# Another order of work in the first node stage of a four-layer graph network

## What was changed

The root of block n-1 (and of the second norm that goes with it) is taken at the start of ScalarE's step n and not late in step n-1; the reciprocal and the shift follow in the middle of VectorE's step n. ScalarE makes its two groups of C2 ahead of C1 and not behind. TensorE transposes C2 at the end of a step, of block n-4, and not at the start of the next. VectorE's part of C2 is no longer the first thing of its step but follows the shift, and uses scale and shift instead of mean and scale. The statistics of F are counted one step earlier. In `combine`, and in `Norm.stats` of other stages, two additions become one over two columns; `combine` no longer makes the mean.

```diff
--- before.py
+++ after.py
@@ -251,6 +251,7 @@
             def __init__(self, name, c, P, G):
                 self.st = sb(f"{name}_st", [P, G, 6], c=c)
                 self.w = sb(f"{name}_w", [P, 6, G], c=c)
+                self.both = sb(f"{name}_both", [P, G, 2], c=c)
                 self.mean = sb(f"{name}_mean", [P, G], c=c)
                 self.rstd = sb(f"{name}_rstd", [P, G], c=c)
                 self.var_ready, self.root_ready = sem(f"{name}_var_ready"), sem(f"{name}_root_ready")
@@ -262,14 +263,13 @@
                     me.done(v.bn_stats(st[0:P, g, :], X(g)))
                 me.settle()
 
-                me.done(v.tensor_tensor(w[0:P, 0, 0:G], st[0:P, 0:G, 1], st[0:P, 0:G, 4], ALU.add))
                 me.done(v.tensor_tensor(w[0:P, 1, 0:G], st[0:P, 0:G, 1], st[0:P, 0:G, 4], ALU.subtract))
-                me.done(v.tensor_tensor(w[0:P, 2, 0:G], st[0:P, 0:G, 2], st[0:P, 0:G, 5], ALU.add))
+                me.done(v.tensor_tensor(self.both[0:P, 0:G, :], st[0:P, 0:G, 1:3], st[0:P, 0:G, 4:6], ALU.add))
                 me.settle()
-                me.done(v.tensor_scalar(mean, w[0:P, 0, 0:G], 0.5, None, ALU.mult))
                 me.done(v.tensor_tensor(w[0:P, 3, 0:G], w[0:P, 1, 0:G], w[0:P, 1, 0:G], ALU.mult))
+                me.done(v.tensor_scalar(mean, self.both[0:P, 0:G, 0], 0.5, None, ALU.mult))
                 me.settle()
-                v.scalar_tensor_tensor(w[0:P, 4, 0:G], w[0:P, 3, 0:G], D / 4.0, w[0:P, 2, 0:G],
+                v.scalar_tensor_tensor(w[0:P, 4, 0:G], w[0:P, 3, 0:G], D / 4.0, self.both[0:P, 0:G, 1],
                                        ALU.mult, ALU.add).then_inc(self.var_ready, 1)
 
             def spread(self, what, P, G):
@@ -1191,16 +1191,14 @@
                 st, w = T.st, T.w
                 me.settle()
                 for P, a, z in parts(at):
-                    me.done(v.tensor_tensor(w[0:P, 0, a:z], st[0:P, a:z, 1], st[0:P, a:z, 4], ALU.add))
                     me.done(v.tensor_tensor(w[0:P, 1, a:z], st[0:P, a:z, 1], st[0:P, a:z, 4], ALU.subtract))
-                    me.done(v.tensor_tensor(w[0:P, 2, a:z], st[0:P, a:z, 2], st[0:P, a:z, 5], ALU.add))
+                    me.done(v.tensor_tensor(T.both[0:P, a:z, :], st[0:P, a:z, 1:3], st[0:P, a:z, 4:6], ALU.add))
                 me.settle()
                 for P, a, z in parts(at):
-                    me.done(v.tensor_scalar(T.mean[0:P, a:z], w[0:P, 0, a:z], 0.5, None, ALU.mult))
                     me.done(v.tensor_tensor(w[0:P, 3, a:z], w[0:P, 1, a:z], w[0:P, 1, a:z], ALU.mult))
                 me.settle()
                 for P, a, z in parts(at):
-                    last = v.scalar_tensor_tensor(w[0:P, 4, a:z], w[0:P, 3, a:z], D / 4.0, w[0:P, 2, a:z], ALU.mult, ALU.add)
+                    last = v.scalar_tensor_tensor(w[0:P, 4, a:z], w[0:P, 3, a:z], D / 4.0, T.both[0:P, a:z, 1], ALU.mult, ALU.add)
                 last.then_inc(s_var, 1)
 
             def over_row(what, P, a, G):
@@ -1275,6 +1273,13 @@
                         last.then_inc(s_h, 1)
 
                     def step(at):
+                        o = at.back(1)
+                        if parts(o):
+                            ready(act, s_var, o)
+                            w = norm[o.pair()].w
+                            for P, a, z in parts(o):
+                                last = act.activation(w[0:P, 5, a:z], w[0:P, 4, a:z], ACT.Sqrt, bias=eps_col[0:P, :], scale=1.0 / D)
+                            last.then_inc(s_root, 1)
                         o = at.back(LAG + 2)
                         if is_item(o, NB):
                             turned(o, pT2, H2, ACT.Relu, s_t2, s_f, s_h2)
@@ -1291,31 +1296,24 @@
                                 last = act.activation(F[o.slot][:, g0:g0 + n, 0:P], pF[:, h, 0:n * P].rearrange("p (g n) -> p g n", g=n), ACT.Relu,
                                                       bias=cols[:, B_NODE:B_NODE + 1])
                             last.then_inc(s_fr, 1)
-                        if parts(at):
-                            ready(act, s_var, at)
-                            w = norm[at.pair()].w
-                            for P, a, z in parts(at):
-                                last = act.activation(w[0:P, 5, a:z], w[0:P, 4, a:z], ACT.Sqrt, bias=eps_col[0:P, :], scale=1.0 / D)
-                            last.then_inc(s_root, 1)
                         o = at.back(1)
-                        if is_item(o, NB):
-                            P, G = shape(o)
-                            k = o.pair()
-                            ready(act, s_m, o)
-                            free(act, s_t1, o, 2)
-                            for g in range(G):
-                                last = act.activation(C1[k][0:P, g, :], X[o.slot][0:P, g, :], ACT.Relu, bias=shift[k][0:P, g:g + 1], scale=norm[k].rstd[0:P, g:g + 1])
-                            last.then_inc(s_c1, 1)
+                        T = o.pair()
                         b = at.back(LAG + 1)
                         if is_item(b, NB):
                             P, G = shape(b)
-                            T = o.pair()
                             ready(act, s_m, o)
                             free(act, s_t2, b, 2)
                             for g in range(G - ACT_G, G):
                                 last = act.activation(C2[b.pair()][0:P, g, :], X2[b.slot][0:P, g, :], ACT.Identity, bias=shift[T][0:P, NG + g:NG + g + 1],
                                                       scale=norm[T].rstd[0:P, NG + g:NG + g + 1])
                             last.then_inc(s_c2a, 1)
+                        if is_item(o, NB):
+                            P, G = shape(o)
+                            ready(act, s_m, o)
+                            free(act, s_t1, o, 2)
+                            for g in range(G):
+                                last = act.activation(C1[T][0:P, g, :], X[o.slot][0:P, g, :], ACT.Relu, bias=shift[T][0:P, g:g + 1], scale=norm[T].rstd[0:P, g:g + 1])
+                            last.then_inc(s_c1, 1)
                         o = at.back(LAG + 3)
                         if is_item(o, NB):
                             P, G = shape(o)
@@ -1340,9 +1338,6 @@
                         last.then_inc(s_t, 1)
 
                     def step(at):
-                        o = at.back(LAG + 2)
-                        if is_item(o, NB):
-                            turn(o, C2, pT2, s_c2, s_h2, s_t2)
                         o = at.back(2)
                         if is_item(o, NB):
                             turn(o, C1, pT1, s_c1, s_h1, s_t1)
@@ -1367,6 +1362,9 @@
                                     last = pe.matmul(pZ[0:P, h, g * D:(g + 1) * D], H1[o.pair()][:, g0 + g, 0:P], WsT[:, :], start=False, stop=True,
                                                      skip_group_check=True)
                             last.then_inc(s_z, 1)
+                        o = at.back(LAG + 1)
+                        if is_item(o, NB):
+                            turn(o, C2, pT2, s_c2, s_h2, s_t2)
                     pipeline(pe, NB, LAG + 2, step)
 
                 @block.vector
@@ -1376,15 +1374,6 @@
                         v.memset(H1[k][D:D + 1, :, :], 1.0).then_inc(s_one, 1)
 
                     def step(at):
-                        b = at.back(LAG + 1)
-                        if is_item(b, NB):
-                            P, G = shape(b)
-                            T = norm[at.back(1).pair()]
-                            free(v, s_t2, b, 2)
-                            for g in range(G - ACT_G):
-                                last = v.tensor_scalar(C2[b.pair()][0:P, g, :], X2[b.slot][0:P, g, :], T.mean[0:P, NG + g:NG + g + 1], T.rstd[0:P, NG + g:NG + g + 1],
-                                                       ALU.subtract, ALU.mult)
-                            last.then_inc(s_c2, 1)
                         o = at.back(3)
                         if is_item(o, NB):
                             P, G = shape(o)
@@ -1402,12 +1391,35 @@
                         if is_item(at, NB):
                             P, G = shape(at)
                             landed(v, s_x, at)
-                            free(v, s_c1, at, 2)
                             for g in range(G):
                                 me.done(v.bn_stats(norm[at.pair()].st[0:P, g, :], X[at.slot][0:P, g, :]))
+                        o = at.back(1)
+                        b = at.back(LAG + 1)
+                        T = norm[o.pair()]
+                        if parts(o):
+                            ready(v, s_root, o)
+                            if is_item(o, NB):
+                                free(v, s_c1, o, 2)
+                            if is_item(b, NB):
+                                free(v, s_c2, b, 2)
+                                free(v, s_c2a, b, 2)
+                            for P, a, z in parts(o):
+                                me.done(v.reciprocal(T.rstd[0:P, a:z], T.w[0:P, 5, a:z]))
```

(30 more changed lines are left out.)

## The program it belongs to

```python
def _layernorm(x, axis=-1, eps=1e-05):
    m = jnp.mean(x, axis=axis, keepdims=True)
    v = jnp.var(x, axis=axis, keepdims=True)
    return (x - m) / jnp.sqrt(v + eps)
...
h = jnp.maximum(_layernorm(x), 0.0)
x = x + _L1_gnn_ref(h, ...)    # relu(h @ Ws.T + bs + agg @ Wn.T + bn)
h = jnp.maximum(_layernorm(x), 0.0)
x = x + _L2_gnn_ref(h, ...)    # first of it: relu(h @ W_node + b_node), then a batch norm over all nodes
```

## The kernel as it stood

| | |
|---|---|
| median of 3 executions | 4177.87 us (4155.1 to 4182.03) |
| profiled execution | 4151.91 us, span 4150.2 us |
| busy, share of the span: PE / DVE / ACT / POOL | 77% / 73% / 39% / 58% |
| transposes of the node stages (L1339), first and last start | 1257.0 and 2273.0 us |

### One profiled run, no edit

The page is one execution under the profiler, slowest core; times in us unless marked ns, Lnnn a source line. Parts: engine busy times, 40 slices in busy tenths (PEclk is TensorE's granted clock), DMA queues, the critical chain, the costliest instruction groups (busy, mean ns, idle before and its releaser), DMA issues. The chain is left out here.

```text
span 4150.2 us, 72920 instructions
## 1 busy us (share of the span) xinstructions
PE 3210.3 (77%) x18155; PEld 2570.4 (62%) x18155; DVE 3031.2 (73%) x11409; ACT 1602.0 (39%) x3321; POOL 2408.8 (58%) x1828
## 2 busy tenths in 40 slices
PE   6668888849986777777777688888799947877654
PEld 1357777736665555556555455655699947777553
DVE  8868888848876777777776667767577758886554
ACT  0012222214546767776765344444200036664000
POOL 3688877868767777222222433333177765552887
PEclk9878888867877888888887678777655568887555
DMA  9546566663326666555554678777433322221221
GB/s 326 140 101 123 115 121 117 120 57 78 79 58 178 182 179 184 165 161 159 165 162 123 181 225 231 233 228 224 119 83 82 81 78 74 73 74 34 61 58 45
DMA packets 588162, 547.11 MB, mean 132 GB/s; under 512 B 431720, under 2 KB 477558, under 8 KB 587251
## 3 DMA queue, kind: packets, MB, share of 16 engines
q1 hardware_dynamic: 377425, 383.32, 33.3%
q0 software_dynamic: 185600, 85.32, 12.2%
q10 hardware_dynamic: 24994, 77.00, 5.6%
HBM read 334.92 MB, written 249.89 MB: 141 GB/s over the span
## 5 line engine op out<-in xcount | busy, mean ns | idle before, releaser
L1263 POOL DMA_INDIRECT edge_rows<-x_table,dst_i x200 | 242.1, 1211 | 488.0 <-SPq L1235 411.6
L1339 PE MATMUL n_pt<-ident,n_c 128*96 128x128 f32 x1566 | 304.2, 377 | 236.2 <-issue 160.1
L1506 POOL DMA_INDIRECT l_x<-x_table,l_idx x200 | 245.8, 1229 | 409.2 <-issue 377.9
L531 POOL DMA_INDIRECT x_table<-l_tot,l_to x200 | 404.7, 2024 | 100.2 <-issue 57.4
L1339 PEld LDWEIGHTS n_pt<-ident,n_c 128*96 128x96 f32 x1566 | 267.1, 181 | 262.8 <-issue 244.6
L626 PEld LDWEIGHTS l_plook<-deg_h,l_hot 128*125 128x125 f16 x3200 | 317.5, 152 | 82.7 <-issue 82.4
L1506 POOL DMA_INDIRECT l_x<-out_dram,l_idx x200 | 250.6, 1253 | 183.0 <-issue 175.3
L1845 POOL DMA_INDIRECT out_dram<-edge_rows,end_i x200 | 264.5, 1322 | 152.7 <-issue 144.7
L626 PE MATMUL l_plook<-deg_h,l_hot 128*125 128x196 f16 x3200 | 326.6, 270 | 34.2 <-DVE l_sq L751 21.9
L513 POOL DMA_INDIRECT l_x<-in_x_dram,dst_i x200 | 251.2, 1256 | 138.3 <-DMA l_x<-in_x_dram,dst_i 73.6
L945 POOL DMA_INDIRECT out_dram<-l3b_o,l3b_idx x200 | 254.1, 1271 | 116.9 <-DVE l3b_o L2085 66.6
(11 more groups left out here) (293 smaller groups left out, 8672.3 us busy)
## 6 DMA issues: line engine op xcount, KB each, us to landing
n_x<-x_table SPq DMA_DIRECT2D x194, 384.0 KB, 3.1
x_table<-in_x_dram SPq DMA_DIRECT2D x16, 2343.8 KB
n_ag<-agg_table SPq DMA_DIRECT2D x97, 384.0 KB, 4.4
x_table<-n_x SPq DMA_DIRECT2D x97, 384.0 KB, 4.7
f_table<-n_f ACTq DMA_DIRECT2D x97, 384.0 KB, 3.0
n_ft<-f_table SPq DMA_DIRECT2D x97, 384.0 KB
out_dram<-n_x SPq DMA_DIRECT2D x97, 384.0 KB, 5.5
agg_table<-zeros ACTq DMA_DIRECT2D x48, 768.0 KB
```

What stands on the lines that cost most here:

```text
L531: pool.indirect_dma_start(x1, bass.IndirectOffsetOnAxis(ap=to[g % R][:, u:u + 1], axis=0), TOT[g % R][:, u, :], None, compute_op=ALU.add). ...
L1263: pool.indirect_dma_start(U[:, t, 0:D], None, x2, bass.IndirectOffsetOnAxis(ap=dst_i[:, t:t + 1], axis=0)).then_inc(s_xd, 16)
L1339: last = pe.transpose(p[:, g // 4, (g % 4) * P:(g % 4 + 1) * P], C[at.pair()][0:P, g, :], ident[0:P, 0:P])
L1506: pool.indirect_dma_start(X[at.slot][:, u, :], None, table, bass.IndirectOffsetOnAxis(ap=idx[at.slot][:, u:u + 1], axis=0)).then_inc(s_gat ...
```

## Measured

Run time went down by 5.1%.

The changed kernel takes 3958.0 us (median of 4, 3946.2 to 3963.9); the kernel before, with one more run beside it, 4179.95 us. The ratio is 0.9487 (95% interval 0.946 to 0.9514), by which some 214 us are gained (the medians lie 222 us apart): faster, as forecast, but by twice the 105 us forecast, and outside the range.

What follows compares the result with a forecast made beforehand. A ring between ScalarE and TensorE, 10.62 us a step, was to lose 1.5 us of transposes, counted as 1.1, and 0.2 us of root; over 98 blocks about 105 us, giving 4073 us, 4035 to 4125 in 8 of 10 cases.

Steps and rivals of the forecast that it cites:

- the ring of waits between ScalarE and TensorE: First node stage: ScalarE's C1 and C2, TensorE's transposes and products for F, then eviction and root set the step, 10.62 us around.
- no full engine: First node stage: no engine is full in steps of 10.3 us; TensorE, ScalarE and VectorE each wait 2.2 to 2.3 us.
- half of the 16 transposes: TensorE's transposes of C2 move into the time ScalarE makes C1; half of 3.07 us, about 1.5 us a step, goes.
- 0.2 us for the root: The root moves into ScalarE's wait for the transposes, taking an estimated 0.2 us of 1.35 us out of the step.
- The step that failed: First node stage, time left around after the change: 3.77 + 1.53 + 2.46 + 0.17 + 1.15, or 9.1 us.
- The deduction: Of the 1.5 us saved on the transposes only 1.1 us is counted, as some new short waits are expected.
- TensorE's own 8.35 us a step: TensorE's work alone, 10.62 - 2.27 us a step in the first node stage: close, but it does not take over.
- its 2.2 us wait for the root: VectorE in the first node stage gives up this wait and stays under 8.2 us a step.
- The other side: Reciprocal and shift come too late for ScalarE's C2 and C1, adding over 1.5 us per block; slower by over 1%: 0.05.
- the operation less in other stages: Stages other than the first node stage: the saved operation is counted as nothing.

## Afterwards

### Why the prediction was right in direction and too small in size

**Main cause.** The kernel became 5% faster because ScalarE makes its two groups of C2 (the result of the second norm) ahead of C1 (that of the first), and TensorE transposes C2 at the end of its step and not at the start of the next. With these two moves alone, and nothing else of the change, the kernel took 3968.9 us against 4164.0 (ratio 0.9531), and the first node stage 812.9 us, as with the whole change (813.3; before 1016.0). They act twice. They take the transposes of C2 out of the ring of waits between ScalarE and TensorE, and they shorten TensorE's idle time ahead of the transposes from 2.3 to 1.3 us a step (1.1 with the whole change), with which the granted clock stayed at 1.00, where before it had fallen to 0.50 in most steps (mean 0.85).

**What bounds the stage.** The prediction said that a ring sets the step, and no full engine: ScalarE makes C1 and C2, TensorE transposes them and multiplies for F (the node projection, from the transposed C2), ScalarE evicts F and makes the next. That held: the ring after, 8.20 us in the trace, is the step of 8.16 us.

**What leaves the ring.** The prediction took out half of the 16 transposes, 1.5 us, and 0.2 us for the root. For the first there is a run at full clock in the old order, the kernel before with eight useless transposes (the filler) in TensorE's idle time of each step: its 9.52 us a step stand against 8.16 us with the new order, 1.4 us a step, or 129 us of the stage (942.4 to 813.3). That this lies so near 1.5 is in part luck: in the filler kernel the 16 transposes took 1.92 us, so that half of them is 1.0, and 0.3 us is TensorE's wait for the copy of H2 (the transposed C2), which the new order all but removes. The second came to nothing beside the two moves: with the root where it had been, the stage took as long (812.9 and 813.3 us). The 0.2 us left ScalarE's way from the eviction to C2 (1.36 to 1.16 us), but with the root moved the copy of H2 stands behind it, and the products for F began 1.15 us after the transposes and not 0.96. With root, norm and the fewer operations changed and the two moves put back, the kernel gained 0.2% (ratio 0.9978), 9 us, where 0.2 us a step would have been 20.

**The step that failed.** What was left of the ring, "3.77 + 1.53 + 2.46 + 0.17 + 1.15, or 9.1 us", took TensorE's terms from a step in which its clock was down: it was at 0.50 for about 3 us of the transposes and products. The eight transposes came to 1.15 us in place of 1.53 and the products for F to 1.95 in place of 2.46; these two make 0.9 us a step, nearly the whole gap between 9.1 and 8.2. About 0.1 of it is not the clock: the 3.07 us of the 16 transposes overlap the products by 0.2 us, so that with them the terms add up to 10.8 and not to the 10.62 of the step, and half of that went into the 1.53. The profile before showed the sign: a median of 421 ns for a transpose whose shortest took 244, and a granted clock of 0.85 in a stage on a single core. That it is the clock, and not the place of the instructions, the filler showed: with the old order kept, it held the clock at 1.00 and brought the kernel from 4164.0 to 4091.8 us (ratio 0.9825), the stage from 1016.0 to 942.4. In the other direction, 1.4 us more of ScalarE's work in the changed kernel let TensorE's idle time grow to 2.0 us a step; the clock fell again in 48 of 65 steps (mean 0.82), and the step grew by 2.4 us, not 1.4.

So the 203 us of the stage are about 74 us of clock (1016.0 to 942.4) and 129 us of order, in this order of counting.

**The deduction.** The prediction counted 1.1 us of the 1.5, for new short waits, as TensorE's own 8.35 us a step came so close to the ring. Those 8.35 us hung on the same clock: at 1.00 TensorE was busy 341.7 us in 49 steps, 7.0 us each. New waits in the ring hardly came: TensorE idled 3.9 us in 49 steps ahead of the products for F, and ScalarE's wait for the transposes fell to 2.4 us. This is the smaller part of the miss: 0.4 us over 98 blocks is 39 us. The two misses, 0.9 and 0.4 us, come to 1.0 us in the mean step (2.1 us gained, 1.1 forecast), as the step that the terms were read from was 0.3 us longer than the mean one (10.62 and 10.3 us).

**VectorE.** That it gives up its 2.2 us wait for the root and does not take over held (366.8 us busy in 49 steps, 7.5 us a step). But the wait was a result of the ring and no cost of its own: with the two moves alone, root and reciprocal where they had been, it vanished too, and with the two moves put back VectorE idled 2.1 us a step for F in its place.

**The other side.** The strongest way to a slower kernel was that the reciprocal and the shift, now behind the statistics, come too late for ScalarE. They do not: the shift is done at 1702.88 in a step in which ScalarE, held up by the products for F, begins C2 at 1704.89.

**The other stages.** The prediction counted the operation less in other stages as nothing. In the profiles the first transposes of the node stage start at 1255.0 to 1257.0 us in the three kernels with the old statistics and at 1261.9 to 1265.7 in the three with the new ones, 5 to 11 us later. With one profiled execution of each, it is not shown that the new statistics cost this; a gain they did not bring.

### What to carry to other kernels

Ahead of a sum, look at the granted clock inside the step, not only at its mean: durations taken where it is at half are those of the old schedule, and a change that shortens TensorE's idle time may shorten TensorE's instructions as well. On such a ring put the work that the next engine needs late in its turn behind the work that it needs first, and the work that only a later step needs into the other engine's idle time. A few useless transposes in the idle time are a cheap test of how much the clock costs.

### What the runs showed of the hardware that was not expected

The clock fell and rose again within single steps of 10 us. In the kernel before, from 1300 to 2000 us, the trace has a fall to 0.50 in 56 of 67 steps. In 47 of the 56 it came while TensorE still stood idle, as in this step:

```profile
1724.00:1725.00 1.00, 0.00 (x0) 0.00 (x0) 0.97 (x3) 0.88 (x3) 0.00 (x0) 0.79 0.00 0
1725.00:1726.00 1.00, 0.88 (x4) 0.84 (x5) 1.00 (x7) 0.00 (x0) 0.00 (x0) 0.50 0.00 0
```

In the other nine it came as TensorE's work began or up to 1.0 us into it: in one, after an idle time of 2.2 us and 1.0 us of transposes at full speed, the clock stood at 0.50 from 1902.1 to 1905.4, while TensorE was busy without a break. With 1.4 us more of ScalarE's work in the changed kernel, 27 of 48 falls came after the work had begun. 0.50 and 1.00 are the two levels of 1.2 and 2.4 GHz. In the kernels in which TensorE's idle time a step was 1.1 to 1.4 us the clock was 1.00 throughout the 400 us looked at; with 2.0 to 2.3 us it fell in most steps, and its mean was 0.82 to 0.85. What decides in which step it falls is not shown: before, the idle time was 2.2 to 2.3 us in steps with a fall and in steps without. The Trainium skill, "TensorE: Matmul & The Clock Gate", section "HAM oscillation — how this bites in real kernels", describes a loop whose waits let the clock be throttled again on each turn, so that the next burst of matmuls starts cold. The trace of the kernel before agrees for the 47 steps in which the clock was down before the transposes began; in the step at 1902.1 the burst had begun at full speed.

That more work on TensorE makes a kernel faster was also unexpected: with eight filler transposes a step (43.6 us of TensorE's time in 42 steps) the program was 1.75% faster.
